# A layer of linear attention, softmax attention and mixture of experts: new order of steps, scores from bf16 parts, and expert results by choice and token

## The edit

The list of steps is written anew and covers everything, transfers of SyncE too. The softmax branch comes ahead of most of the linear attention, and the expert blocks lie among the linear chunks: at routing four of eight chunks now have their o steps ahead, and the chunks' steps stand between the blocks' steps.

- Scores: q and k are each split in three bf16 parts (they were fp32 in two parts). Six pairs of parts lie one over the other on 96 partitions, and one bf16 matmul for a head sums them. A half of the stack comes in by one load instead of 16.
- Weight parts: the rests of chunk weights come from VectorE in chunks 0, 5, 6, 7 and from GpSimd in the others; the rests of expert weights come from VectorE alone (GpSimd had 768 of 1024 columns of one piece in three).
- Result rows: put stores (no add) each row of a block at `choice * 512 + token` of a table in DRAM, unchained; after the last put the table is read back in four loads (back), added (mix) and the output stored (fin).
- Banks of PSUM for scores and mixed values join the ring when softmax attention is over.
- The loads of expert weights 2 and 3 wait for the first two blocks of token rows; weight parts of blocks and chunks no longer share tiles.
- GpSimd's DMA scratch is 4096 bytes.

```diff
+ALONG = (0, 0, 0, 2, 1, 1), (1, 2, 0, 0, 0, 1)
+LOW_ON_DVE = (0, 5, 6, 7)
+XD, BACK_AFTER, BANKS, SCORES, MIXED = 2, NB - 3, 8, 5, 7     # collected here from several lines
@@ weights of expert blocks
-            if j % 2 == 0:
-                return stack[a][:, n * EW:(n + 1) * EW].rearrange("p (c n) -> p c n", c=2)
-            halves = Wa[a][:].rearrange("p (c n) -> p c n", n=EW // 2)
-            return (halves[:, 0:2], halves[:, 2:6:3], halves[:, 6:8])[n]
+            slot = 3 * (j % 2) + n
+            if slot == 4:
+                return F[a][:, 2:4].rearrange("p n c d -> p (n c d)").rearrange("p (c n) -> p c n", c=2)
+            home, at = (further, a * EW) if slot == 5 else (stack[a], slot * EW)
+            return home[:, at:at + EW].rearrange("p (c n) -> p c n", c=2)
@@ SyncE: the stacks
-            def stack_qk(b):
-                sp.wait_ge(fqk_stored[b], 64)
-                for hh in range(2):
-                    for r in range(4):
-                        for n, (to, a) in enumerate(((qstack, r % 2), (kstack, r // 2))):
-                            heads = stack_store[b, n, a].rearrange("(t hh d) s -> hh d t s", hh=2, d=FD)[hh]
-                            at = 64 * hh + FD * r
-                            sp.dma_start(to[at:at + FD, b * GP:(b + 1) * GP, :].bitcast(F32), heads).then_inc(stacks_in[b], 16)
+            def store_part(b, n, a):
...
+                for g in range(GROUPS):
+                    if ALONG[n][g] == a:
+                        sp.dma_start(stack_store[b, n, :, g], fqk[b][:, n, a]).then_inc(fqk_stored[b][n], 16)
+            def load_stack(b, n):
+                sp.wait_ge(fqk_stored[b][n], 16 * GROUPS)
+                rows = stack[n][0:FK, b * GH * S // 2:(b + 1) * GH * S // 2].bitcast(BF16)
+                sp.dma_start(rows, stack_store[b, n].rearrange("d g h s -> (d g) (h s)")).then_inc(stacks_in[b], 16)
@@ SyncE: rows and results
+                elif kind == "back":
+                    _, n, half = s
+                    for parity in range(YR):
+                        sp.wait_ge(put[parity], 16 * len(range(parity, NB, YR)))
...
+                    sp.dma_start(back[n][:, 2 * half:2 * half + 2, :],
+                                 rows(y_places[n * S:(n + 1) * S])[:, 2 * half:2 * half + 2]).then_inc(back_in[n][half], 16)
+                elif kind == "fin":
+                    half = s[1]
+                    w.on("dve", ADD_LAST[half])
+                    sp.dma_start(rows(out)[:, 2 * half:2 * half + 2], acc[:, 2 * half:2 * half + 2, :]).then_inc(stored, 16)
@@ GpSimd
                 elif kind == "ew":
                     j = s[1]
+                    if j in (2, 3):
+                        for n in range(2):
+                            pool.wait_ge(xj_in[n], 16)
...
-                elif kind == "ws":
-                    j = s[1]
-                    w.on("act", s)
-                    hi, lo = (columns(block_weight(a, j, 0), 0, POOL_TO) for a in range(2))
-                    last = nc.gpsimd.tensor_tensor(lo, columns(raw_weight(j, 0), 0, POOL_TO), hi.bitcast(F32), ALU.subtract)
                 elif kind == "put":
                     j = s[1]
                     w.on("act", ("dn", j))
-                    if j:
-                        pool.wait_ge(put, 16 * j)
-                    else:
-                        pool.wait_ge(base_stored, 16)
-                    pool.indirect_dma_start(out=out, out_offset=bass.IndirectOffsetOnAxis(ap=number_of[:, j:j + 1], axis=0),
-                                            in_=yb[:, j % YR], in_offset=None, compute_op=ALU.add).then_inc(put, 16)
+                    pool.indirect_dma_start(out=y_places, out_offset=bass.IndirectOffsetOnAxis(ap=number_of[:, j:j + 1], axis=0),
+                                            in_=yb[:, j % YR], in_offset=None).then_inc(put[j % YR], 16)
@@ TensorE: scores
                     for j in range(2):
-                        rows = slice(64 * j, 64 * j + 64)
-                        nc.tensor.matmul(scores[:, j, 0:(i + 1) * P], qstack[rows, hp, i * P:(i + 1) * P],
-                                         kstack[rows, hp, 0:(i + 1) * P], start=True, stop=False)
+                        head = 2 * hp + j
+                        nc.tensor.matmul(scores[:, j, 0:(i + 1) * P], qstack[:, head, i * P:(i + 1) * P],
+                                         kstack[:, head, 0:(i + 1) * P], start=True, stop=False)
@@ VectorE
+                elif kind == "W":
+                    _, c, j = s
+                    last = rest(chunk_weight(1, c, j).rearrange("p c n -> p (c n)"), raw_a[:, j, :],
+                                chunk_weight(0, c, j).rearrange("p c n -> p (c n)"))
...
                     hi, lo, raw = block_weight(0, j, n), block_weight(1, j, n), raw_weight(j, n)
-                    if n == 0:
-                        hi, lo, raw = (columns(part, POOL_TO, EW) for part in (hi, lo, raw))
-                    elif n == 2:
-                        link(nc.vector.tensor_copy(columns(hi, ACT_TO, EW), columns(raw, ACT_TO, EW)))
                     last = rest(lo, raw, hi)
@@ launch
+    nc = bacc.Bacc("TRN2", target_bir_lowering=False, num_devices=CORES, dynamic_dma_scratch_size=4096)
```

## What the kernel has to compute

```python
xn = layernorm(x)                                   # x: 8 x 512 x 256, fp32
# linear attention: 32 heads of 64
q, k, v = relu(xn @ Wq), relu(xn @ Wk), xn @ Wv
attn = (q @ (k.T @ v)) / clip(q @ k.sum(axis=seq), 1e-6)     # per head
a = attn @ Wo + bo
# FFN branch: causal softmax attention, 16 heads of 16, then a top-2 mixture of 8 experts
r = rmsnorm(xn, w_ln1)
q, k, v = r @ Wq.T, r @ Wk.T, r @ Wv.T
y = xn + softmax(causal(q @ k.T / 4)) @ v @ Wo.T
m = rmsnorm(y, w_ln2)
logits = m @ Wr.T                                   # 8 experts
top2, probs = top_k(logits, 2), softmax(of the two)
moe = sum over the two experts of prob * (silu(m @ Wg.T) * (m @ Wu.T)) @ Wd.T    # 256 -> 512 -> 256
out = x + a + (y + moe)
```

## The kernel as it stood

| | before |
|---|---|
| median of 3 runs | 377.6 us (375.84 to 379.75) |
| profiled execution, slowest core: its span | 375.7 us |
| spans of the 8 cores | 365.2 to 375.7 us |
| PE busy | 310.4 us (83%) |
| VectorE (DVE) busy | 255.8 us (68%) |
| ScalarE (ACT) busy | 197.7 us (53%) |
| GpSimd (POOL) busy | 127.0 us (34%) |
| mean DMA rate | 128 GB/s |
| chain that ended last | PE 54%, DMA 16%, DVE 12%, SyncE's queue (SPq) 7% |

### Profiler output for the unedited kernel

The page is one execution under the profiler, slowest core; times in us unless marked ns, Lnnn a source line. Parts: engine busy times, 40 slices in busy tenths (PEclk is TensorE's granted clock), DMA queues, the critical chain, the costliest instruction groups (busy, mean ns, idle before and its releaser), DMA issues.

```text
span 375.7 us, 5808 instructions; the slowest of 8 cores (365.2 to 375.7 us)
## 1 busy us (share of the span) xinstructions
PE 310.4 (83%) x2253; PEld 268.9 (72%) x2253; DVE 255.8 (68%) x517; ACT 197.7 (53%) x385; POOL 127.0 (34%) x116
## 2 busy tenths in 40 slices
PE   1287449599999999999999999959987987787970
PEld 0267327588887888888988999948875876576760
DVE  4236616268788587778568996536679699999950
ACT  3325206477656674766466570335536577667730
POOL 5023100323300141130035400651057577787732
PEclk9869958799999999999999997967999899999997
DMA  7609999626993020120013030633468699899422
GB/s 109 199 20 263 127 127 128 150 84 153 143 115 128 30 82 32 31 84 2 2 56 85 22 148 0 201 114 57 168 224 244 207 281 292 294 278 250 142 30 28
DMA packets 23419, 48.17 MB, mean 128 GB/s; under 512 B 6368, under 2 KB 13536, under 8 KB 21472
## 3 DMA queue, kind: packets, MB, share of 16 engines
q1 hardware_dynamic: 18688, 21.18, 29.0%
q0 software_dynamic: 4704, 26.63, 24.6%
HBM read 40.02 MB, written 7.78 MB: 127 GB/s over the span
## 4 chain that ended last, share of the span: by engine, by line
PE 54%; DMA 16%; DVE 12%; SPq 7%; issue 4%; POOL 3%; ACT 2%; another core or an unknown queue 1%; POOLq 0%; ACTq 0%
PE ring L548 34%; DMA out<-raw_a,number_of 9%; DMA raw_a<-wa 6%; PE scores L646 5%; DVE Wa_lo L891 4%; SPq L375 4%; PE ring L655 4%; PE ring L611 3%; PE scores L649 2%; PE ring L555 2%; PE mixed L669 2%; DMA raw_r<-wr 2%; POOL kstack L522 1%; PE ring L614 1%; ACT Wa_hi L734 1%
## 5 line engine op out<-in xcount | busy, mean ns | idle before, releaser
L482 POOL TENSOR_TENSOR Wa_lo<-raw_a,Wa_hi 128x512 fp32r<-128x512 f32 x32 | 41.0, 1292 | 172.8 <-ACT Wa_hi L734 172.8
L548 PE MATMUL ring<-Wa_hi,xT_hi 128*128 128x256 f32 x128 | 38.7, 302 | 5.0 <-POOL Wa_lo L482 4.3
L734 ACT ACTIVATE pv<-ring 128x512 f16<-128x512 f32 (+4 forms) x66 | 26.6, 443 | 29.4 <-PE ring L655 26.3
L734 ACT ACTIVATE kq_hi<-ring 128x512 fp32r<-128x512 f32 x47 | 28.1, 597 | 25.8 <-PE ring L548 22.3
L548 PE MATMUL ring<-Wa_lo,xT_hi 128*128 128x256 f32 x128 | 37.1, 290 | 0.0
L548 PE MATMUL ring<-Wa_hi,xT_lo 128*128 128x256 f32 x128 | 37.0, 289 | 0.0
L990 DVE TENSOR_REDUCE minus_max<-scores 128x2 f32<-128x1024 f32 (+3 forms) x32 | 26.2, 820 | 13.8 <-PE scores L649 13.6
L531 POOL DMA_INDIRECT out<-raw_a,number_of x15 | 28.5, 1901 | 20.2 <-DMA out<-raw_a,number_of 19.8
L734 ACT ACTIVATE sc<-scores,minus_max 128x512 f32<-128x512 f32 (+3 forms) x64 | 30.3, 530 | 8.7 <-DVE minus_max L990 8.6
L646 PE MATMUL scores<-kstack,qstack 64*128 64x512 f32 (+3 forms) x64 | 27.1, 423 | 8.9 <-DMA kstack<-stack_store 8.5
L994 DVE TENSOR_TENSOR pv<-ring,pv 128x512 f16<-128x512 f32 (+3 forms) x64 | 28.7, 484 | 8.0 <-ACT pv L734 7.8
(11 more groups left out here) (245 smaller groups left out, 986.1 us busy)
## 6 DMA issues: line engine op xcount, KB each, us to landing
raw_a<-wa SPq DMA_DIRECT2D x32, 256.0 KB, 3.3
raw_e<-we POOLq DMA_DIRECT2D x3, 1536.0 KB
pv<-we POOLq DMA_DIRECT2D x3, 1536.0 KB
tokens<-we POOLq DMA_DIRECT2D x2, 1536.0 KB
qstack<-stack_store SPq DMA_DIRECT2D x16, 128.0 KB, 11.9
kstack<-stack_store SPq DMA_DIRECT2D x16, 128.0 KB, 12.6
x_places<-zeros SPq DMA_DIRECT2D x1, 1920.0 KB, 18.9
raw_a<-x_places SPq DMA_DIRECT2D x15, 128.0 KB, 4.3
```

The source lines that it names most:

```text
L482: last = nc.gpsimd.tensor_tensor(chunk_weight(1, c, j).rearrange("p c n -> p (c n)"), raw_a[:, j, :], chunk_weight(0, c, j).rearrange("p c ...
L548: last = nc.tensor.matmul(to, left(a, c), right(b, c), start=n == 0, stop=n == len(pairs) - 1)
L734: return nc.scalar.activation(to, src, func, **kw)
```

## Timing with the edit

The edit saved 16.2% of the run time.

The changed kernel takes 317.2 us (median of 5 runs, 312.9 to 320.4), the kernel before 376.5 us beside it; the ratio is 0.838 with a 95% interval of 0.828 to 0.848. In some runs the cores of one die have a lower granted clock and take longer; the medians of all runs, which are given here, lie within 2 us of those without such runs, except with each score matmul issued twice, where only the two runs without a slowed die are given.

What follows compares the result with a forecast made beforehand. TensorE was taken to bound most of the kernel, VectorE the stretch from 300 to 350 us. The sum was 377.6 - 16 - 14 - 6 + 4 = 345.6 us; predicted 346 us, between 330 and 363.

Steps and rivals of the forecast that it cites:

- 6 us off the 8.9 idle us from 300 to 350 us: Expert stretch: VectorE takes over GpSimd's columns, and four instead of two linear chunks fill TensorE's gaps: 6 us less.
- VectorE's load hardly grows, as GpSimd's subtraction had slowed it.: Expert stretch: the same 1024-column subtraction took 3.41 and 1.12 us, the first read as slowed by GpSimd's own subtraction.
- The puts' chain against read-back, addition and store: even.: Kernel's end: chain with 19.8 us of waits goes; tail of about 12 us comes, against 12.6 idle TensorE us: even.
- 16 us by the bf16 scores.: Softmax scores: 64 fp32 matmuls take 27.1 us, estimated 11 as one bf16 product each: 16 us less on TensorE.
- 14 us off the start-up.: Start-up: four large stack loads replace 32 small ones; waits for stacks (8.5 us) and next chunk's weights shrink: 14 us less.
- GpSimd's small scratch and more work on VectorE: +4 us.: Four chunks' weight rests and third parts of q and k load VectorE; GpSimd's scratch may hold its transfers: 4 us more.

## Afterwards

### Why the prediction went the right way and fell short by 29 us

The forecast was 346 us (330 to 363); measured were 317.2 us. The direction was right, but the term for the new order was far too small, the puts' term was missing its gain, and a charge for more work on VectorE never came.

**The main cause.** 35 of the 59 us come from two parts together: the new order, which lays the 15 expert blocks among four linear chunks, and the removal of GpSimd's subtraction from the blocks. With both undone and all else as changed, the kernel took 351.8 us; with the old order alone put back 342.9 us, with GpSimd's subtraction alone put back 343.4 us, with neither 317.2 us. Either part alone gives 8 or 9 us, the second one then 26.

The traces show what each kernel still pays; how much of the 35 us belongs to each item was not isolated. A block needs 1.5 MB of weights. With the old order alone put back, the blocks stand close together, the DMA engines are at 0.90 and 295 GB/s over 60 us, and the chain waits 11.8 and 11.0 us for weights; the new order spreads them (253 and 198 GB/s). Also, with the old order 12.7 us lie between the last matmul and the end, and with the new one 5.4 us. With GpSimd's subtraction alone put back, five loads of weights were issued 3 to 17 us later than in the changed kernel (2 to 13 us on another core), ScalarE waited 19.2 us for weights where it waited 0.3 us, and PE waited 9.5 us for GpSimd's piece itself. With both undone the weights mostly came in time (0.9 us of waits), and the subtractions of VectorE and GpSimd and the 12.7 us behind the last matmul were in the chain instead. So either cure alone leaves another limit in place.

**"6 us off the 8.9 idle us from 300 to 350 us"** was the step that failed most: the term for the new order and VectorE's takeover of the subtractions, put at 6 us, measured 35 us. It took the idle time of PE in one window as all that the order could give. From 200 us to the end PE was idle for 31.7 us before (144.0 busy of 175.7) and for 7.4 us after (106.5 busy of 113.9). It also named VectorE (47 of 50 us busy) as the limit there and passed over the DMA share of 0.97 in the same row, although with the old order alone put back it was the transfers that stood in the chain.

**"VectorE's load hardly grows, as GpSimd's subtraction had slowed it."** VectorE's load did not grow, but the mechanism was not the one that counted. VectorE's busy time is 257.7 us against 255.8, with far more work in it, since the 1024-column subtraction takes 1.22 us throughout. But when GpSimd subtracted zeros beside it (42 subtractions, 43.4 us) a group of VectorE's slowed to as much as 1.52 us in the mean and the kernel took 316.6 us, no more than without. In the new order it was GpSimd's place in the blocks' path that cost, by its queue and by its own 1.9 us per piece, not its company; for the old order this was not run. The runs do not separate queue and latency, but the weights that land late are in the chain with 11.4, 9.0 and 8.1 us. One reading was slightly off: the 1.12 us, which the prediction took as a subtraction left alone, is the part of an instruction that the chain shows. The whole instructions of the kernel before took 3.41 and 1.23 us (start, us, what):

```profile
324.95 3.41 DVE L891 TENSOR_TENSOR Wa_lo<-tokens,Wa_hi 128x1024 fp32r<-128x1024 f32 x1 [0.39 <-ACT Wa_hi L734]
328.60 1.23 DVE L891 TENSOR_TENSOR Wa_lo<-tokens,Wa_hi 128x1024 fp32r<-128x1024 f32 x1
```

**"The puts' chain against read-back, addition and store: even."** Wrong by about 10 us. The kernel before with its puts unchained took 368.1 us against 378.3. The other side, about 12 us for read-back, addition and store, would have come true with the old order, where 12.7 us lie behind the last matmul. But the new tail is short: 5.4 us from the last matmul to the end, because the last output products of the linear attention (48 matmuls, 5.9 us in the chain) lie behind the last expert block and cover its put and most of the read-back.

**"16 us by the bf16 scores."** The durations of the group went from 27.1 to 17.1 us, but these overlap. From the start of one head's score to the next it was 0.53 us before and 0.23 us after at 384 columns, and about 0.30 us less at the other three widths as well, which for 64 heads makes about 19 us of PE's time. So the saving on PE was about as large as forecast; what failed is to count all of it as time of the kernel. Issuing each score matmul twice added about 9 us of PE's time and cost 1 to 3 us; by the same share the 19 us were worth 2 to 6 us, an estimate, as no run put the fp32 scores back. In softmax attention the scores lie in a loop with maximum, exponential and transposes, and PE is not always what is waited for.

**"14 us off the start-up."** Right in size, in part by luck. To compare in nearly the same order, take the changed kernel with the old order and GpSimd's subtraction put back: it had issued 338 matmuls by 70 us, where the kernel before had issued 323 by 85 us, 15 us later; its chunk-1 weights were split at 55.7 instead of 69.1 us. The mechanism, fewer and larger stack loads, is only partly borne out: with 32 loads of one head each, or 24 loads to 16 partitions each, the changed kernel took 319.9 and 320.0 us, at most 3 us more and inside the intervals. About 5 us, an estimate from the waits, are another part that the prediction did not name: before, ScalarE's first scaling waited 4.7 us for constants that it does not read (one counter for four loads), and PE waited 7.7 us behind it; w_ln1 has a counter of its own now, and PE's wait is 0.4 us. What else is in the 15 us (a quarter fewer bytes in the stack loads, 3 against 4 MB, small packets and few partitions at once) was not isolated.

**"GpSimd's small scratch and more work on VectorE: +4 us."** No sign of it in the waits.

**TensorE's clock was in no term.** PE's busy time itself fell by 27 us, more than the scores can explain by their durations (10 us). From 12 to 24 us the granted clock was 0.64 in the kernel before, a mean of its two levels (1.2 and 2.4 GHz), with PE busy for 4.33 of 12 us, and 1.00, the upper level throughout, in the changed one, with PE busy for 11.61 us; the mean clock of the profiled core went from 0.925 to 0.965. A start-up matmul of 128x512 columns took 554 ns before and 407 ns after. So fuller work and a higher clock came together in the start-up; how much of the 59 us is the clock's was not isolated, and it is contained in the terms above.

The budget that the runs leave: 376.5 us before; 10 off by the puts, against 7 that the read-back adds in the old order (an estimate, from 12.7 us behind the last matmul against 5.2 in the kernel before with its puts unchained and no read-back); about 15 by the start-up and 2 to 6 by the scores; 35 by order and GpSimd together, in which those 7 are won back. The sum is 55 to 59 against the 59 measured. The terms for puts, start-up and scores were read in different kernels and may overlap, so this is a rough account; only the 35 us and the 10 us of the chain come from runs that undo them. The wait of weights 2 and 3 for token rows, taken out alone, left 318.3 us: its effect can't be told from none.

### What to carry to other kernels

Count an engine's idle time over the whole stretch that a new order can reach, not over one window, and read the DMA share beside the busiest engine. Keep the queue that issues the loads free of work that waits for another engine; an instruction of 2 us that waits there sends later loads out up to 17 us later. Judge what a matmul costs by the distance between starts, not by its duration, and ask how much of it the kernel waits for. Undo parts in pairs as well as singly: here each of two parts looked like 26 us, and together they were 35.

### What the runs showed of the hardware

A GpSimd subtraction beside VectorE raised VectorE's 1024-column fp32 subtraction from 1219 ns to 1278 to 1517 ns in the mean. Stack loads of 1 KB packets on 96 partitions, and loads to 16 partitions of 8 KB each, started the scores only 2.2 and 1.2 us later than loads of 96 x 8 KB, whereas 32 loads of fp32 to 16 partitions in 2 KB packets kept the DMA engines full at about 128 GB/s from 36 to 68 us. A bf16 score matmul of 96 rows by 384 columns had a duration of 332 ns where the fp32 one of 64 rows had 440 ns, but the next instruction started 0.17 us behind it instead of 0.37 us: the durations show 0.11 us of gain where the distance shows 0.20 us.
